# Order of the first group, of the late constants and of the Gram banks' opening in an attention and expert block

**Profiler page.** One profiled execution on the slowest core, in us unless ns is written; L12 is line 12 of the kernel. 1 busy time (PEld: TensorE's weight loads), 2 busy tenths in 40 slices (PEclk: granted clock), 3 DMA queues, 4 the chain that ended last, 5 costly groups with the idle time before them and its releaser, 6 DMA issues. The chain is left out here.

```text
span 1314.9 us, 42599 instructions
## 1 busy us (share of the span) xinstructions
PE 1263.5 (96%) x18291; PEld 722.2 (55%) x18291; DVE 476.0 (36%) x1238; ACT 1052.9 (80%) x1198; POOL 221.5 (17%) x310
## 2 busy tenths in 40 slices
PE   6989799999999999999999999999999999998978
PEld 4544335555555555555555555555555555556867
DVE  4964102322322222223223222222222222225977
ACT  5759799888888888888888888988888888882221
POOL 3211720111111110111111110100111111103860
PEclk9999899999999999999999999999999999999999
DMA  5569484474456456446546464555565664733333
GB/s 180 206 185 259 146 235 104 116 184 122 120 149 166 120 131 184 120 120 181 130 124 140 147 146 120 163 128 126 142 155 116 142 174 119 214 112 125 110 96 128
DMA packets 161331, 193.44 MB, mean 147 GB/s; under 512 B 64024, under 2 KB 128536, under 8 KB 157688
## 3 DMA queue, kind: packets, MB, share of 16 engines
q1 hardware_dynamic: 152104, 173.03, 49.3%
q0 software_dynamic: 9040, 17.71, 4.9%
HBM read 154.63 MB, written 35.95 MB: 145 GB/s over the span
## 5 line engine op out<-in xcount | busy, mean ns | idle before, releaser
L958 ACT ACTIVATE shared<-ps 128x1024 f32<-128x1024 f32 x1024 | 970.8, 1038 | 125.6 <-PE ps L1089 125.4
L1112 PE MATMUL ps<-shared,work 128*17 128x256 f32 x7680 | 479.3, 380 | 0.5 <-issue 0.5
L1089 PE MATMUL ps<-mov,stat 52*128 52x512 f32 x2048 | 342.3, 433 | 10.3 <-ACT shared L958 5.9
L980 DVE TENSOR_TENSOR work<-ps,work 128x256 f32<-128x256 f32 x268 | 113.8, 425 | 572.1 <-PE ps L1134 569.0
L1112 PEld LDWEIGHTS ps<-shared,work 128*17 128x17 f32 x7680 | 219.3, 98 | 152.8 <-issue 30.6
L1089 PEld LDWEIGHTS ps<-mov,stat 52*128 52x128 f32 x2048 | 167.4, 185 | 189.5 <-issue 125.6
L1125 PE MATMUL ps<-XNW,work 128*32 128x256 f32 x2496 | 197.8, 390 | 0.0
L1134 PE MATMUL ps<-work,XNW 128*32 128x128 f32 x4992 | 192.6, 273 | 0.0
L1134 PEld LDWEIGHTS ps<-work,XNW 128*32 128x32 f32 x4992 | 148.9, 110 | 52.8 <-issue 0.2
L805 POOL DMA_DIRECT2D y_slots<-work x39 | 22.0, 565 | 584.4 <-DVE work L986 563.2
L1125 PEld LDWEIGHTS ps<-XNW,work 128*32 128x32 f32 x2496 | 51.7, 108 | 107.5 <-issue 100.5
(11 more groups left out here) (169 smaller groups left out, 662.2 us busy)
## 6 DMA issues: line engine op xcount, KB each, us to landing
XNW<-in_L_ffn_W_dram SPq DMA_DIRECT2D x78, 1024.0 KB, 6.8
stat<-q_parts SPq DMA_DIRECT2D x192, 128.0 KB
mov<-q_parts SPq DMA_DIRECT2D x192, 64.0 KB
q_parts<-XNW SPq DMA_DIRECT2D x16, 512.0 KB, 5.2
xg<-in_L_attn_x_dram SPq DMA_DIRECT2D x12, 512.0 KB, 4.0
x_slots<-work SPq DMA_DIRECT2D x1, 4992.0 KB, 17.5
early<-x_slots SPq DMA_DIRECT2D x156, 32.0 KB, 2.2
early<-in_L_ffn_b_dram SPq DMA_DIRECT2D x39, 128.0 KB, 8.1
```

Source lines behind the costliest of these rows:

```text
L958: nc.scalar.activation(probs[:, q % DEEP], ps[:, at:at + 2].rearrange("p a b -> p (a b)"), ACT.Exp, scale=head_scale).then_inc(probs_ready, 1)
L980: ins = nc.vector.tensor_tensor(ysb[:, slot], ps[:, EX, 0:D], ysb[:, slot], ALU.add)
L1089: last = nc.tensor.matmul(ps[:, at + r], stat[rows, head % 2, m * P:(m + 1) * P], mov[rows, head % 2, half * 512:(half + 1) * 512], start= ...
L1112: last = nc.tensor.matmul(ps[32 * j:32 * j + VW, AV, half * 256:(half + 1) * 256], Vh[:, head % 2, m], probs[:, q % DEEP, j * 256:(j + 1) ...
```

**Timings so far.**

| | us |
|---|---|
| median of 3 runs | 1313.94 (1313.77 to 1315.37) |
| the profiled execution | 1316.68 |
| its span, first to last instruction | 1314.9 |
| PE busy | 1263.5 (96%) |
| ACT busy | 1052.9 (80%) |
| DVE busy | 476.0 (36%) |
| POOL busy | 221.5 (17%) |

**Reference program.**

```
xn   = layernorm(x)
z    = layernorm(xn) * ln1_w + ln1_b
q, v = z @ Wqk_t, z @ Wv_t                       # 16 heads of 16 channels
attn = softmax((2 q.q' - |q|^2 - |q'|^2) / 4 * tau)   # 2048 x 2048 in each head
x1   = xn + (attn @ v) @ Wo_t * gamma1
a2   = layernorm(x1) * ln2_w + ln2_b
x2   = x1 + channel_attention(a2) * gamma2       # 8 heads of 32 channels, over the Gram matrix of a2
e    = argmax(xn @ router_W + router_b);  g = softmax(...)[e]
out  = x + x2 + g * (relu(xn @ W1[e] + b1[e]) @ W2[e] + b2[e])
```

**Modification.** There are four edits. (1) In the first block ACT copies the first turned rows and makes the first rows of XN before it waits for the constants and spreads the shift; (2) PE makes the first group's q ahead of `shift_q`, which now stands next to `shift_v`. `bq` is still copied ahead of `take_q(0, 0)`. (3) In the second block DVE's late constants become a function that is called behind the normalisation of head 0; ahead of head 0's turn a wait for all stores of w is added, since `o_rows` lies where `wp` was. (4) In the third block the memset of banks 4 and 5, its semaphore and PE's wait are gone, and the first matmul into each Gram bank carries `start=True`.

```diff
--- before.py
+++ after.py
@@ -606,16 +606,16 @@
                     nc.scalar.activation(wqk[:, c], wqk_raw[:, c], ACT.Identity, scale=l1w[:, c:c + 1])
                     last = nc.scalar.activation(wv[:, c], wv_raw[:, c], ACT.Identity, scale=l1w[:, c:c + 1])
                 last.then_inc(weights_scaled, 1)
+                for k in range(KC):
+                    take_turned(0, 0, k)
+                make_xn(0, 0)
                 act.wait_ge(consts_made, 1)
                 act.wait_ge(const_loaded, 16 * N_CONST)
                 for c in range(KC):
                     last = nc.scalar.activation(l1bw[:, c], ones[:, :], ACT.Identity, scale=l1b[:, c:c + 1])
                 last.then_inc(shift_spread, 1)
-                for k in range(KC):
-                    take_turned(0, 0, k)
                 act.wait_ge(shifts_ready, 1)
                 nc.scalar.copy(bq[:, :], ps[:, 7, 0:KC]).then_inc(shifts_taken, 1)
-                make_xn(0, 0)
                 act.wait_ge(shifts_taken, 1)
                 take_q(0, 0)
                 act.wait_ge(shifts_ready, 2)
@@ -691,6 +691,7 @@
 
                     product_q(G, par)
                     if first:
+                        shift_q()
                         shift_v()
                     if not last:
                         turn(G + 1, 1 - par, 0)
@@ -702,7 +703,6 @@
                 pe.wait_ge(consts_made, 1)
                 for k in range(KC):
                     turn(0, 0, k)
-                shift_q()
                 pe.wait_ge(weights_scaled, 1)
                 group(0, 0, first=True)
                 group(1, 1)
@@ -814,6 +814,9 @@
         def turn_o(head):
 
             at_least(nc.vector, o_ready, head)
+            if head == 0:
+                for par in range(2):
+                    nc.vector.wait_ge(w_stored[par], 2 * 16 * GROUPS // 2)
             nc.vector.wait_ge(av_done, PER_HEAD * (head + 1))
             nc.vector.transpose(o_rows, ps[:, AV]).then_inc(o_turned, 1)
 
@@ -1047,11 +1050,13 @@
                 mark(nc.vector.tensor_copy(emap[:, :], ek1[0:1]))
                 nc.vector.tensor_copy(pos_u[:, :], mx).then_inc(routed, 1)
 
-                dve.wait_ge(late_loaded, 16 * N_LATE)
-                mark(nc.vector.tensor_tensor(wo[:, :, :], wo[:, :, :],
-                                             g1r[:, :].unsqueeze(1).broadcast_to([P, KC, D]), ALU.mult))
-                mark(nc.vector.tensor_scalar(tauc[:, :], tauc[:, :], CQ_SCALE, None, ALU.mult))
-                mark(nc.vector.tensor_reduce(diag[:, :], ident[:, :].rearrange("p (a b) -> p b a", b=CD), AX.X, ALU.add))
+                def late_constants():
+
+                    dve.wait_ge(late_loaded, 16 * N_LATE)
+                    mark(nc.vector.tensor_tensor(wo[:, :, :], wo[:, :, :],
+                                                 g1r[:, :].unsqueeze(1).broadcast_to([P, KC, D]), ALU.mult))
+                    mark(nc.vector.tensor_scalar(tauc[:, :], tauc[:, :], CQ_SCALE, None, ALU.mult))
+                    mark(nc.vector.tensor_reduce(diag[:, :], ident[:, :].rearrange("p (a b) -> p b a", b=CD), AX.X, ALU.add))
 
                 plan = expert_plan()
                 taken = takings(plan)
@@ -1074,6 +1079,8 @@
                     if ends:
                         norm_o(head)
                         head += 1
+                        if head == 1:
+                            late_constants()
 
             @block.tensor
             def _(pe):
@@ -1223,7 +1230,6 @@
         a2_ready = sem("a2_ready")
         expert_added = sem("expert_added")
         x_added = sem("x_added")
-        gram_cleared = sem("gram_cleared")
         gram_done = sem("gram_done")
         gram_copied = sem("gram_copied")
         corner_turned = sem("corner_turned")
@@ -1362,7 +1368,6 @@
             def _(dve):
                 turn_o(HEADS - 1)
                 dve.wait_ge(o_turned, NB * H)
-                nc.vector.memset(ps[:, 4:6], 0.0).then_inc(gram_cleared, 1)
                 norm_o(HEADS - 1)
 
                 def tile(v, G, t):
@@ -1537,7 +1542,7 @@
                     bank = ps[:, 4 + G // GB]
                     for t in range(GT):
                         nc.tensor.matmul(bank[:, 0:D], a2g[:, par, t, 0:P], a2g[:, par, t],
-                                         start=False, stop=False, skip_group_check=True)
+                                         start=(G % GB == 0 and t == 0), stop=False, skip_group_check=True)
                         last = nc.tensor.matmul(bank[:, D + P:2 * D], a2g[:, par, t, P:D], a2g[:, par, t, P:D],
                                                 start=False, stop=False, skip_group_check=True)
                     last.then_inc(gram_done, 1)
@@ -1611,7 +1616,6 @@
                     turn_a2(G, par)
                     project(G + 3, 1 - par)
 
-                pe.wait_ge(gram_cleared, 1)
                 for G in range(3):
                     project(G, G % 2)
                 for G in range(GB):
```

**Predicted.** It took waits on the path to the end as the bound: head 0's turn, the Gram memset, the start's chain. 7.1 + 3.75 + 0.3 = 11.15 us off the median 1313.94 gave 1302.8, range 1301.0 to 1306.5.

**Effect.** Run time went down by 0.61%.

The changed kernel takes **1305.9 us** (median of 4 runs, 1304.81 to 1307.63); the kernel before, run beside it, 1313.86 (4 runs, 1313.01 to 1315.37). The ratio is 0.9939, 95% interval 0.9922 to 0.9957: **8.0 us less**, between 5.6 and 10.2. The forecast was 1302.8 with a range of 1301.0 to 1306.5: faster, inside the range, and 3.1 us too low.

What follows compares the result with a forecast made beforehand.

Steps and rivals of the forecast that it cites:

- Part 1: Head 0's end: late constants moved behind its normalisation remove the DMA wait ahead of its turn; gain 7.1 us.
- Part 2: Last stage's start: opening Gram banks by flag removes the memset and PE's wait, and the clock stays up; gain 3.75 us.
- The rows with long idle ahead are those in which the clock fell: Last stage's start: reason given for taking the upper end, 3.75 us, from ends of 0.9 and 3.75.
- if the clock fell all the same: Last stage's start: case where PE's clock falls despite the flag, giving a gain of 2.0 us.
- Part 3: Start: earlier turned rows and q product ahead of the shifts; gain 0.3 us, ends a loss of 1.2 and gain of 0.8.
- A: Last stage: PE does not start with the block, or its clock falls there anyway; 1304.5 to 1305.6 us; chance 0.14.
- E: Start: its lower end, with the rest as forecast; 1304.3 us; chance 0.07.
- B: Head 0: w stores land after its products, as late as 136.46, and moving the constants gives nothing; 1309.9 us; chance 0.03.
- C: Experts' stage: first tile late by more than its 4.3 us to spare; at worst 7.1 given back, 1309.9 us; chance 0.04.
- D: Start: PE's clock stays low; with the rise near 49, slower by over 0.2%, at 1317 us; chance 0.04.

Runs made afterwards that it cites:

- e1: Kernel before with only the late constants moved behind head 0's normalisation and the wait for the w stores added; 1308.03 us, ratio 0.9953.
- e3: Kernel before with only the start's two reorderings (turned rows before the constants' wait, q's product before the shifts); 1314.99 us, ratio 1.0008.
- e4: The kernel before, unchanged, run again for a second trace; 1314.35 us, ratio 0.9997.
- a2: Kernel before with the three late constant operations moved behind head 0, DVE's wait for the late loads left in place; 1310.83 us, ratio 0.9981.
- g3_wait_later: Kernel before with the Gram memset kept, but PE waiting for it only ahead of the first Gram product; 1313.09 us, ratio 0.9994.
- b1_no_start: Changed kernel with the start put back to the order of before; 1306.49 us, ratio 0.9946 to the kernel before.
- n_after_again: The changed kernel once more, without an edit; 1306.47 us, ratio 0.9946 to the kernel before.
- e2_gram_only: Kernel before with only the Gram banks opened by the flag, without memset and PE's wait; 1313.51 us, ratio 0.9985.

**Why the prediction was right or wrong.**

**Part 1, mechanism right, 7.1 forecast, 6.2 (4.5 to 7.9) measured alone.** Every sign came: no wait on PE, no hole on ACT, line 1051's operations behind the second transpose, the w stores landed. The term was taken from a hole of 7.36 us, which is the longest of five traces with the same code there (7.36, 6.71, 6.09, 5.81, 3.08). By the table the stretch shrinks from a mean of 71.72 (those five) to a mean of 65.94 (four), by 5.8 us.

**Part 2, mechanism right, size wrong: 3.75 forecast, 2.0 (0.7 to 3.4) measured alone.** This is the step that failed most. "The rows with long idle ahead are those in which the clock fell" made a rule of one execution. In four further traces (e1, e3, e4, a2) PE had the memset's wait ahead of its first projection, of 2.42 us in each, and there the clock stayed at full speed. What is always there is the wait's own cost, 6.45 less 4.38, 2.07 us; the clock's fall, 1.70 us (8.15 less 6.45), stands in one of five traces; how often it comes in executions without a trace is not known. The forecast's sign for this step, statistics 3.7 us sooner, came out in the two first profiles and was no proof of the size. The prediction's 2.0, "if the clock fell all the same", fits the number for another reason: in four of the five traces with the wait, and in all five without it, the clock does not fall at the first projections. The wait and the memset cost 1.7 and 0.4 us of the 2.07 (g3_wait_later).

**Part 3, a gain of 0.3 forecast; alone, 1.1 more (0.1 less to 2.2 more); put back, no difference.** Both lie within the ends given (a loss of 1.2, a gain of 0.8), though the interval of the first reaches beyond. The starts forecast, 13.15 and 27.5, were 13.05 and 26.47. What was mis-sized most is today's side of the comparison: the w product was taken to start at 26.81 before and at 26.5 after; it starts at 25.42 in the mean of the seven traces with the old order and at 25.95 in the mean of the three with the new one. The first profile's q product ended at 21.58, and in b1_no_start, with that order, at 19.87; the first logits stand at 96.47 in the one and at 94.92 in the other. In the seven traces with the old order the first logits come at 95.06 in the mean, in the three with the new one at 95.78. The direction of these means is that of a small loss; the times cannot confirm it.

**The sum.** The terms were read off an execution that was 2.74 us above its median, and then taken from the median. But part of that excess lay in the very stalls that were priced. Against e4_before_again, whose execution is close to its own median, the first profile has 1.86 us more ahead of the first logits, 0.92 more at head 0 and 1.70 more in the last stage, and 2.14 less in heads 1 to 31: 2.3 us together, the difference of the two spans. The 0.92 and the 1.70, 2.6 us, are in the terms of parts 1 and 2; subtracting these terms from the median took this excess away twice, and it is most of the 3.1 us by which the forecast was too low. Taking the terms out of the profiled execution gives 1316.68 less 11.15, 1305.5, near the 1305.9 of the changed kernel, in part by luck: the 1.86 us at the start are in no term, and the heads that followed were 2.14 us short. The measured parts, 6.2 and 2.0 with the start between 0 and a loss of 1.1, make 7.1 to 8.2, against 8.0 and 7.1 for the whole in its two sets of runs. That the time lies inside the range is partly luck as well: its upper end, 1306.5, came from rivals A and E, of which A did not happen and E is not decided, and terms that were read too large used that room up.

**Rivals.** Of A's two conditions neither holds: PE starts with the block, and its clock reads 1.00 in the last stage's first us. Its time, 1304.5 to 1305.6, is nearest to the result all the same, since it left out the clock's fall. B and C are out: PE releases the turn, and DVE turned the first expert tile at 192.66, 7.96 us sooner than in the earlier trace rows, without a wait. D is out, as the shift products took 0.95 us, half of the earlier trace rows: PE had reached the full pace by 18.6. E, a loss of 1.2 at the start, fits e3_start_only (1.1 more) and not the pair n_after_again and b1_no_start (no difference); it is not decided.

**What to carry to other kernels.**

Before a stall is priced, look whether it has its full length in a second execution of the same code: the hole behind a wait on a DMA's landing (3.08 to 7.36 us here) or a fall of the clock (0 or 1.70 us) is a distribution, and one profile is one draw from it. If the profiled execution lies above the median, part of the excess may be in the stalls one means to remove, as 2.6 us were here; price them at their usual length, or subtract them from the profiled execution and leave it there. A wait for something that is needed only a thousand us later belongs behind the first work that another engine waits for.

**What the runs showed of the hardware.**

The clock after the same idle differed between executions. After 2.42 us of waiting PE ran the last stage's first 32 products in 8.86 us once (granted clock 0.50) and in 7.17 in four other traces (1.00). Behind the 2.2 to 2.6 us of idle ahead of the first Gram products it fell to 0.50 in e2_gram_only, g3_wait_later and, a little later, b1_no_start, and not in the other seven; PE's next projection then starts 5.2 to 5.3 us after the first Gram product instead of 3.6. Behind some 2.05 us of idle ahead of the channel attention's products it fell in e2_gram_only and g3_wait_later, and not in the first profile, e3_start_only and a2_wait_kept (2.05 to 2.13 us of idle).

A fall cost only what no later wait of PE took up. In b1_no_start the 1.7 us at the first Gram products left 0.1 at the end (111.3 against 111.2), as PE's later wait for DVE was 2.12 us and not 3.37. The fall at the channel attention's products cost some 1.0 us of the 1.2 and 1.5 that e2_gram_only and g3_wait_later lost "to the end".

At head 0 the clock was down in every trace with a hole: the eight products behind 2.00 to 5.17 us of idle took 1.91 us in five traces, at 0.50; in g3_wait_later, behind 1.57 us, they took 1.23 and the clock fell to 0.50 within the next 2 us.

PE also halts, at no wait that the profile names, at a few heads of the experts' stage. One of them, in b1_no_start:

```profile
852.68 0.49 PE L1141 MATMUL ps<-work,XNW 128*32 128x128 f32 x9 [0.44 <-issue]
```

From head 1's turn to the last one it took between 1025.44 and 1028.58 us, and in the changed kernel itself 1027.65 and 1025.44. These 2 to 3 us differ from execution to execution at a few recurring heads, whatever the kernel, and are as large as the spread of the runs. Their cause was not tried and stays open.
